# Four banks of row maxima and three of scores in attention's PSUM, where there were three and four

### What does this kernel compute?

```python
def attention(x, w_qkv, w_out):                       # x: 4 x 2048 x 256, 16 heads of 16
    q, k, v = split(einsum('bte,fe->btf', x, w_qkv))
    scores = einsum('bihd,bjhd->bhij', q, k) * 16 ** -0.5
    attn = einsum('bhij,bjhd->bhid', softmax(scores, axis=-1), v)
    return einsum('btf,ef->bte', concat_heads(attn), w_out)

x = x + 0.5 * ffn(layernorm(x), w_gate, w_up, w_down)   # ffn: 704 wide, silu, operands rounded to blockwise FP4
x = x + attention(layernorm(x), w_qkv, w_out)
x = x + 0.5 * ffn(layernorm(x), w_gate, w_up, w_down)
```

### What was edited?

The ring of maxima gets a fourth bank, bank 3, and takes its banks in the order 6, 7, 5, 3. Scores get a ring of three banks, 0 to 2, over all steps: score n waits for the exponential of score n - 3, where it waited for that of score n - 4. Late projections use bank 2 alone, and each waits until the one ahead of it has been copied out. The order of work on every engine stays the same.

```diff
--- before.py
+++ after.py
@@ -1415,14 +1415,15 @@
 class Ring:
 
 
-    BANKS = 3
+    HOMES = (6, 7, 5, 3)
+    BANKS = len(HOMES)
 
     def __init__(self):
         self.n = 0
 
     def next(self):
         n, self.n = self.n, self.n + 1
-        return n, (n + 1) % self.BANKS
+        return n, self.HOMES[n % self.BANKS]
 
 
 def project_heads(nc, m, to, tile, alone):
@@ -1514,15 +1515,15 @@
 
 
         ps = m.ps
-        ps_s = ps[:, 0:4]
-        ps_o, ps_b = ps[:, 4], ps[:, 5:5 + Ring.BANKS]
-        ps_p = ps_b[:, 0:2].rearrange("p r (t d) -> p (r t) d", d=D)
-        ps_z = ps_b[:, 2, 0:D]
+        ps_s, SCORE_BANKS = ps[:, 0:3], 3
+        ps_o = ps[:, 4]
+        ps_p = ps[:, 5:7].rearrange("p r (t d) -> p (r t) d", d=D)
+        ps_z = ps[:, 7, 0:D]
         ps_T = ps[:, 0:4].rearrange("p (r k) t -> p r k t", k=KD)
         ps_v = ps[:, 0:2].rearrange("p r (j d) -> p r j d", j=2)
 
         def ps_job(n):
-            return ps[:, 4 + n % EARLY_BANKS] if early(n) else ps[:, 2 + n % 2]
+            return ps[:, 4 + n % EARLY_BANKS] if early(n) else ps[:, 2]
 
         qk_done, v_done, v_kept = sem("qk_done"), sem("v_done"), sem("v_kept")
         high, middle, low = sem("high_part"), sem("middle_part"), sem("low_part")
@@ -1657,7 +1658,7 @@
                             if n >= PROBS // DUO:
 
                                 act.wait_ge(pv_done, n + 1 - PROBS // DUO)
-                            nc.scalar.activation(probs[(DUO * n + c // 2) % PROBS][:, c % 2 * 512:(c % 2 + 1) * 512], ps_s[:, c], ACT.Exp,
+                            nc.scalar.activation(probs[(DUO * n + c // 2) % PROBS][:, c % 2 * 512:(c % 2 + 1) * 512], ps_s[:, (n * 4 + c) % SCORE_BANKS], ACT.Exp,
                                                  scale=float(DH) ** -0.5).then_inc(exped, 1)
                             if r >= 1 and (st, c) == COPY_AT:
                                 copy_out(nc, act, m, r - 1)
@@ -1678,7 +1679,7 @@
                     n, bank = ring.next()
                     t, kb = unit_of(r, k)
                     dve.wait_ge(bank_full, n + 1)
-                    nc.vector.tensor_reduce(mx[:, r % SLOTS, kb, t:t + 1], ps_b[:, bank, :], AX.X, ALU.max).then_inc(bank_free, 1)
+                    nc.vector.tensor_reduce(mx[:, r % SLOTS, kb, t:t + 1], ps[:, bank, :], AX.X, ALU.max).then_inc(bank_free, 1)
 
                 def minus_max(r):
 
@@ -1771,8 +1772,8 @@
 
                     if EARLY_BANKS <= n < EARLY:
                         pe.wait_ge(rested, n + 1 - EARLY_BANKS)
-                    if n >= EARLY + 2:
-                        pe.wait_ge(whole_kept, n - 1 - EARLY)
+                    if n >= EARLY + 1:
+                        pe.wait_ge(whole_kept, n - EARLY)
                     at = (of_k * GROUPS + f) * P
                     for k in range(KD):
                         last = nc.tensor.matmul(ps_job(n), m.w_qkvT[:, k, at:at + P], yT[:, i, k, :],
@@ -1809,7 +1810,7 @@
                     if n >= Ring.BANKS:
                         pe.wait_ge(bank_free, n + 1 - Ring.BANKS)
                     of, at = r % DUO * TILES + t, t // CHUNK * S + kb * 512
-                    nc.tensor.matmul(ps_b[:, bank, :], Q[g % SLOTS][0:PRODUCTS, of * P:(of + 1) * P],
+                    nc.tensor.matmul(ps[:, bank, :], Q[g % SLOTS][0:PRODUCTS, of * P:(of + 1) * P],
                                      K[g % SLOTS][0:PRODUCTS, at:at + 512], start=True, stop=True).then_inc(bank_full, 1)
 
                 def values(r, st):
@@ -1892,11 +1893,12 @@
 
                                 pe.wait_ge(v_kept, V_PIECES - DUO + 1 + c)
                             e, kt = c % DUO, DUO * st + c // DUO
-                            if r * STEPS + st >= 1:
-
-                                pe.wait_ge(exped, (r * STEPS + st - 1) * 4 + c + 1)
+                            n = (r * STEPS + st) * 4 + c
+                            if n >= SCORE_BANKS:
+
+                                pe.wait_ge(exped, n + 1 - SCORE_BANKS)
                             at = (h * DUO + e) * 512
-                            nc.tensor.matmul(ps_s[:, c], K[g % SLOTS][:, e * S + kt * P:e * S + (kt + 1) * P],
+                            nc.tensor.matmul(ps_s[:, n % SCORE_BANKS], K[g % SLOTS][:, e * S + kt * P:e * S + (kt + 1) * P],
                                              Q[g % SLOTS][:, at:at + 512], start=True, stop=True).then_inc(scored, 1)
                         if (r, st) in HEADS_AT:
                             project_early(HEADS_AT.index((r, st)))
```

### Where does the old version spend its time?

One profiled execution on the slowest core, in us unless ns is written; L12 is line 12 of the kernel. 1 busy time (PEld: TensorE's weight loads), 2 busy tenths in 40 slices (PEclk: granted clock), 3 DMA queues, 4 the chain that ended last, 5 costly groups with the idle time before them and its releaser, 6 DMA issues. The chain is left out here.

```text
span 672.2 us, 9827 instructions; the slowest of 8 cores (667.5 to 672.2 us)
## 1 busy us (share of the span) xinstructions
PE 630.7 (94%) x3224; PEld 298.5 (44%) x3224; DVE 566.8 (84%) x1066; ACT 432.2 (64%) x818; POOL 153.5 (23%) x215
## 2 busy tenths in 40 slices
PE   0698999999899999999999999999999999998997
PEld 0575777777655433333223232333332223355675
DVE  5988978897559999999999998999999984688784
ACT  3544456685563577777777788777777777843432
POOL 3465455551043500000100100001001010126421
PEclk9999999999999999999999999999999999999999
DMA  8200000000046440300301203003000000000001
GB/s 241 75 2 5 0 1 0 1 0 1 1 123 163 119 95 1 72 9 1 72 9 31 50 1 73 8 2 71 9 2 4 7 1 9 1 1 0 1 16 48
DMA packets 16579, 22.30 MB, mean 33 GB/s; under 512 B 4112, under 2 KB 12816, under 8 KB 16400
## 3 DMA queue, kind: packets, MB, share of 16 engines
q1 hardware_dynamic: 16528, 21.67, 13.0%
HBM read 14.75 MB, written 5.77 MB: 31 GB/s over the span
## 5 line engine op out<-in xcount | busy, mean ns | idle before, releaser
L1681 DVE TENSOR_REDUCE row_max<-ps 128x1 f32<-128x512 f32 x512 | 323.3, 682 | 24.9 <-PE ps L1812 24.3
L1812 PE MATMUL ps<-K,Q 96*128 96x512 bf16 x512 | 191.8, 382 | 1.4 <-issue 0.9
L1899 PE MATMUL ps<-Q,K 99*128 99x512 bf16 x512 | 169.8, 379 | 0.2 <-ACT V L1631 0.2
L1660 ACT ACTIVATE y<-ps 128x512 f32<-128x512 f32 x256 | 131.9, 603 | 37.4 <-PE ps L1899 37.0
L1660 ACT ACTIVATE yT<-ps 128x512 f32<-128x512 f32 x256 | 132.0, 602 | 37.2 <-PE ps L1899 35.9
L1232 PE MATMUL ps<-w_ffn,zT 128*128 128x352 f32 x384 | 118.3, 460 | 5.3 <-DVE h_f L1095 3.8
L1812 PEld LDWEIGHTS ps<-K,Q 96*128 96x128 bf16 x512 | 49.4, 97 | 152.8 <-DVE row_max L1681 88.4
L1232 PEld LDWEIGHTS ps<-w_ffn,zT 128*128 128x128 f32 x384 | 71.1, 190 | 41.5 <-issue 3.3
L1899 PEld LDWEIGHTS ps<-Q,K 99*128 99x128 bf16 x512 | 49.6, 98 | 54.0 <-ACT y L1660 5.4
L1821 PE MATMUL ps<-yT,V 128*32 128x512 f32 x512 | 68.2, 605 | 0.5 <-ACT yT L1660 0.5
L1821 PE MATMUL ps<-y,V 128*32 128x512 f32 x512 | 68.2, 605 | 0.0
(11 more groups left out here) (150 smaller groups left out, 665.4 us busy)
## 6 DMA issues: line engine op xcount, KB each, us to landing
k_parts<-qk_part SPq DMA_DIRECT2D x24, 128.0 KB
K<-k_parts SPq DMA_DIRECT2D x7, 384.0 KB, 4.9
K<-k_parts SPq DMA_DIRECT2D x7, 256.0 KB, 5.9
q_parts<-qk_part SPq DMA_DIRECT2D x12, 128.0 KB
Q<-q_parts SPq DMA_DIRECT2D x16, 96.0 KB, 2.3
x_res<-in_x SPq DMA_DIRECT2D x2, 512.0 KB, 10.4
x_res<-in_x SPq DMA_DIRECT2D x1, 1024.0 KB, 13.2
Q<-q_parts SPq DMA_DIRECT2D x16, 64.0 KB, 2.1
```

Of the source, the lines that this page charges most:

```text
L1660: nc.scalar.activation(probs[(DUO * n + c // 2) % PROBS][:, c % 2 * 512:(c % 2 + 1) * 512], ps_s[:, c], ACT.Exp, scale=float(DH) ** -0.5). ...
L1681: nc.vector.tensor_reduce(mx[:, r % SLOTS, kb, t:t + 1], ps_b[:, bank, :], AX.X, ALU.max).then_inc(bank_free, 1)
L1812: nc.tensor.matmul(ps_b[:, bank, :], Q[g % SLOTS][0:PRODUCTS, of * P:(of + 1) * P], K[g % SLOTS][0:PRODUCTS, at:at + 512], start=True, sto ...
L1899: nc.tensor.matmul(ps_s[:, c], K[g % SLOTS][:, e * S + kt * P:e * S + (kt + 1) * P], Q[g % SLOTS][:, at:at + 512], start=True, stop=True). ...
```

### What were the times without the change?

| | |
|---|---|
| profiled execution, time | 674.2 us |
| its span, slowest core | 672.2 us |
| TensorE busy | 630.7 us (94%) |
| VectorE busy | 566.8 us (84%) |
| ScalarE busy | 432.2 us (64%) |
| GpSimd busy | 153.5 us (23%) |
| granted TensorE clock, mean of every core | 1.0 of full speed |

### What happened to the run time?

Change in run time: +1.9%.

The changed kernel takes 685.51 us (median of 4 runs, 685.16 to 686.20), the kernel before 672.81 us beside it: 12.7 us or 1.9% slower, ratio 1.019 with a 95% interval of 1.0176 to 1.0203. In the first four runs of the experiments, those of the kernel before beside them included, the cores of at least part of a die had a granted clock of about 0.957 or less, so their times are not compared; what is told of them are cores at full clock (0.999 or 1.0).

What follows compares the result with a forecast made beforehand. The prediction took TensorE's own order of matmuls to set the pace. It summed 13 us for fourth scores, 4 us for copies and minus 1 us for the fourth bank to about 16 us slower: 688 us, range 674 to 699.

Steps and rivals of the forecast that it cites:

- TensorE's order sets the pace: In all 128 steps: TensorE's matmul behind matmul paces the kernel, not VectorE, and a stall inside a step lengthens it.
- A loss of 0.07 to 0.15 us in each of 128 steps, 9 to 19 us: At each step's fourth score: its matmul starts 0.07 to 0.15 us late, waiting for the first score's exponential; 9 to 19 us.
- 4 us for the copies, 0.3 us in each of 15 rounds: In 15 rounds: two copies exceed ScalarE's 0.78 us slack by some 0.3 us, delaying the next step's fourth score; 4 us more.
- A fourth bank of maxima worth 1 us: In the stretch of late projections: a fourth bank removes waits for a free bank of maxima, saving about 1 us.
- The 73.8 us of idle time ahead of the weight loads of maxima: At maxima's weight loads: mostly under values' matmuls; if true waits, 0.1 us gained a step, about 661 us (faster: 0.14).

### Why the time came out inside the range, and two of the prediction's terms did not

The main cause: with three banks, a step's fourth score waits for the exponential of the same step's first one, and in the step of each round in which ScalarE first copies the output of the round before out of PSUM, that exponential is 0.69 us late. Those 14 steps take 3.52 us instead of 2.84, in all 9.5 us. They are the loss of the stretch with maxima, 9.3 of the 13.2 us that the attention lost (328.0 to 337.3 us for the same 1,840 matmuls), where six other steps gave 0.1 us back. With each pair of copies made 0.43 us shorter, by leaving half of the output out, the same steps took 0.43 us less, 3.09 us, and the kernel 680.61 us against 674.79 us of the kernel before. The other 3.9 us lie in the last twelve steps, which have no maxima: there the four scores of a step stand one behind the other, and the fourth waits in every step. With only the score ring put into the kernel before, from first to last score took 371.6 us, as with the whole change (371.5), against 358.3.

- **That TensorE's order sets the pace, and that the fourth score's wait adds to the step:** right. Steps with maxima and without copies stayed at 2.84 us, and in the steps with copies a score held 0.67 us came out as 0.68 us of step.
- **A loss of 0.07 to 0.15 us in each of 128 steps, 9 to 19 us:** this term failed. A quiet step, one with maxima and without copies, lost nothing. The prediction let the fourth score's weight load wait for the first exponential's end, gave the signal 0.05 us and the load its full 0.10 us ahead of the matmul; by these figures the matmul is 0.07 us late, and the 0.15 us stands on no row. The signal was about right (an exponential from 349.81 us, 0.60 us long, and the load at 350.46 us); but the matmul started at 350.48 us, 0.02 us behind the start of the load, and that is just where the matmul ahead of it lets it start, 1.09 us behind the first score as before. The Trainium skill's page "TensorE: Matmul & The Clock Gate" says in "Architectural detail: the array is 16× 32×32, not 1× 128×128" that a matmul can begin before its weight load is complete; the trace agrees, with 0.02 us here and 0.01 us in the step with copies. It was a near thing: an exponential 0.69 us late made the step 0.68 us longer, and with the shorter copies one 0.26 us late made it 0.25 us longer, so that by estimate from these a quiet step had only some 0.01 us to spare.
- **4 us for the copies, 0.3 us in each of 15 rounds:** the mechanism was right, the size was not: 0.68 us in each of 14 steps, 9.5 us (the fifteenth pair of copies lies in the last twelve steps). The prediction took ScalarE's whole 0.78 us of idle time as slack against two copies of 0.58 us, which by its own figures is 0.38 us and not 0.3. But the copies wait for the values that end the round, so 0.27 us of that idle time passes before they start, and only some 0.5 us is left; the exponential starts 1.20 us behind the start of the first copy (345.78 to 346.98 us), and 1.20 less 0.51 is the 0.69 us by which it was late. The same section of that page of the Trainium skill says that ScalarE takes its queue strictly in order; so it is here, where the exponential whose score was out at 346.25 us (started at 345.87, 0.38 us long) started at 346.98 us behind both copies.
- **The steps without maxima:** no term of the sum told them from the others. There nothing lies between the scores, and steps grew from 1.97 to 2.40 us. One of three steps with projections gave 0.83 us back, as the kernel before had waited there 1.19 us for a transfer; in all it is 3.9 us.
- **A fourth bank of maxima worth 1 us:** it was worth 0.1 us. The kernel before had six steps of 2.86 or 2.87 us, and so had the kernel with the score ring alone and three banks of maxima; with four banks they take 2.84 us. In the stretch of late projections, where the prediction put the gain, nothing could be seen: 32.3 to 33.6 us with three banks and the score ring, 32.0 to 35.6 with four. The 73.8 us of idle time ahead of the weight loads of maxima were next to no waits for a bank: with a bank more they were still 67.9 us.

The forecast of 688 us against 685.5 thus came near by luck, on two errors that offset each other: 13 us for quiet steps that was zero, and 4 us for the copies, with nothing of its own for the last twelve steps, where the two came to 13.2. Of the 0.8 us that the median core gained behind the last score, 0.4 us lie ahead of the last group of values, which starts 1.89 us behind the last score before and 1.47 us after, as before it waited for the last exponentials; the rest stays open.

### What carries over to other kernels?

A ring of n buffers is priced by the chain from the fill of one to its release, against the time until the producer wants it back; price that chain where the consumer has a job in front of it, at the seams of rounds and in the last steps, and not only in the quiet step, which here had just enough room (the fourth score is due 1.09 us behind the first, and by estimate 0.01 us of that was spare) and lost nothing. A wait in the trace that ends within the shadow of another instruction costs nothing: read the starts of the matmuls, not the idle time of the weight loads. Before giving a bank to a ring, see from its consumer's idle time and the pace of the steps whether that ring was ever full: here six steps of 0.02 us each were all there was to gain.

### What did the runs show of the hardware that was not expected?

- A matmul whose weights come late starts 0.01 to 0.02 us behind the start of its 0.10 us load, and the next matmul 0.22 to 0.23 us behind that one, against 0.22 us elsewhere, so a late load costs next to nothing of its own length.
- Halving the width of ScalarE's copy out of PSUM from 512 to 256 columns took it from 0.58 to 0.37 us, not to half.
